# Attentions 0 to 2 of a four-layer model: GpSimd's gated bias and pair bias at other places of its order, and another event that frees the projection's bank

## The chip, the cores and the metric

One NeuronCore of a Trainium2 chip runs the whole program in one launch. The metric is the device time of an execution in microseconds; shown are the times of three runs and one execution taken with the hardware profiler. The engines are named as the profile names them: PE is TensorE (PEld its weight loads), DVE is VectorE, ACT is ScalarE, POOL is GpSimd, SP is SyncE, which only issues DMAs here.

## The reference

Four layers work on x of 16 tiles of 128 tokens by 256 features; each layer adds a gated cross-attention and a gated feed-forward part, each on the layer norm of x:

```python
x = x + jnp.tanh(g_xattn[0]) * _L0_xattn_ref(_layernorm(x, axis=-1), ctx_1024, ctx_1024, ...)
x = x + jnp.tanh(g_ffn[0]) * _L0_ffn_ref(_layernorm(x, axis=-1), ...)
...
x = x + jnp.tanh(g_xattn[3]) * _L3_xattn_ref(...)
x = x + jnp.tanh(g_ffn[3]) * _L3_ffn_ref(...)
```

Attentions 0 to 2 have 16 heads of 16 features and an output bias; attention 1 also adds a pair bias to the scores of each tile and masks them:

```python
scores = jnp.einsum('bhqd,bhkd->bhqk', Q, K)
scores = (scores + relative_time) * scale
scores = jnp.where(attn_mask[:, None, :, :], scores, -jnp.inf)
attn = jax.nn.softmax(scores, axis=-1)
...
return out @ Wout.T + bout
```

The feed-forward parts of layers 0 and 1 are mixtures of experts (the second with two experts a token and a shared one), that of layer 2 a soft mixture, that of layer 3 a lookup of expert rows.

## The kernel before

`SmallAttention` makes attentions 0, 1 and 2. A tile b of 128 tokens is two units, u = 2b and 2b + 1, of eight heads each. Every engine has its own program, a loop over u from 0 to 39 written out by hand (`pe`, `act`, `dve`, `pool`, `sp`), so each engine's order is fixed, and the engines meet only in semaphores.

In unit u TensorE makes the scores for the row maxima (`pe_scores_for_max`, banks 0 and 1, L434 the pair bias and L439), the scores less the maxima of unit u - 1 (`pe_scores_for_exp`, banks 2 and 3, L453 and L457) and the weighted values of unit u - 2 (L480). In some units of the first 23 it also projects queries, keys or values of the next group of four tiles (`behind[u]`, L417 and L408). In an even unit it ends with `pe_out_project` (L491), the output projection of tile b = u/2 - 2; in an odd unit it begins with `c.ln_turn` (L138), the transposes of the next layer norm. In units 0 to 12 it also does the "tail" of the part before: transposes of this attention's own input tiles.

VectorE takes the maxima of unit u (`dve_max`, L610), adds the pair bias for unit u - 1 in attention 1 (`dve_bias`, L620), normalises a tile in odd units (`dve_normalize`, L631 to L636), and in an even unit ends with `dve_out`: x plus gate times the projection, straight out of the bank (`update`, L188), then the statistics of the next layer norm (`ln_stats`, L148 and L150). Two units later it applies that norm (`ln_apply`, L163). In the tail it also adds the mixture's gathered rows to x (L1601) for one or two tiles a unit.

GpSimd adds the gated output bias to x beforehand (L749), so `dve_out` waits for `x_gated`; it makes 1/sqrt(variance) (`ln_power`, L155 and L157), casts queries to bf16 for later groups (`pool_project`, L698), makes the pair bias of a tile from its relative times and mask in eight operations (`pool_pair`, L706 to L711), and in the tails of attentions 1 and 2 issues the gathers of the mixture's output (L1534). Its order in a unit: the pair bias of tile u//2 + 1 (odd u, attention 1), the tail, in an even unit the gated bias and `ln_power` of tile u/2 - 2, then the casts. SyncE reloads the inputs of the pair bias two tiles on, when `pair_biased` says that they were used (`sp_pair`, L762).

Banks 6 and 7 go around by `turn`: each projection, output projection and transpose takes the other one, and TensorE waits (`take`) for the event that its last user named in `freed`. For the output projection that event is the variance of the tile, the last instruction of `ln_stats`.

Of the kernel before, what the change touches and what calls it, by code (L numbers as in the profile page):

```python
# [5 lines left out]
ALU, ACT, AX = mybir.AluOpType, mybir.ActivationFunctionType, mybir.AxisListType  # L6
# [3 lines left out]
B, S, D = 16, 128, 256  # L10
# [181 lines left out]
class Begin:  # L192
# [7 lines left out]
    def pool(self):  # L200
        c, g = self.c, self.c.nc.gpsimd
        for m, value in ((c.ident, 0.0), (c.identb, 0.0), (c.neg_ident, 0.0), (c.ones, 1.0), (c.onesb, 1.0),
                         (c.half_power, -0.5)):
            g.memset(m, value).then_inc(*c.consts.up())
        g.wait_ge(*c.consts.at(6))
        for m, value in ((c.ident, 1.0), (c.identb, 1.0), (c.neg_ident, -1.0)):
            g.affine_select(out=m, in_=m, compare_op=ALU.not_equal, fill=value, base=0,
                            pattern=[[-1, P]], channel_multiplier=1).then_inc(*c.consts.up())
        g.affine_select(out=c.before, in_=c.ones, compare_op=ALU.is_gt, fill=0.0, base=0,
                        pattern=[[1, P]], channel_multiplier=-1).then_inc(*c.consts.up())  # L210
# [80 lines left out]
class SmallAttention:  # L291
# [11 lines left out]
    def __init__(self, c, layer, mask, tail, ahead, limit, earlier=None):  # L303
# [35 lines left out]
        sig = c.named  # L339
# [7 lines left out]
        self.scored, self.maxed = sig("scores_for_max"), sig("row_maxima")  # L347
        self.shifted, self.exped = sig("scores_less_max"), sig("probabilities")
        self.weighed, self.o_kept = sig("values_weighed"), sig("attention_normed")
        self.o_projected = sig("attention_projected")  # L350
        self.gbo_set = sig("gated_output_bias")
        if mask:
            self.pair_loaded = [sig(f"pair_loaded{i}", 16) for i in range(2)]
# [132 lines left out]
    def pe_out_project(self, b):  # L486
        c, t = self.c, self.c.nc.tensor
        i = c.turn((self.layer, "out", b))
        t.wait_ge(*self.o_kept.at(b + 1))
        for x in range(KD):  # L490
            mm = t.matmul(c.banks[i][:, 0:D], self.o_col[b % 2][:, x, :], self.wo[:, x, :], start=x == 0, stop=x == KD - 1)  # L491
        mm.then_inc(*self.o_projected.up())
        c.freed[i] = c.of_tile(c.ln_var, self.s + 1, b)

    def carry_pe(self, g):
        for x in self.carried:
# [142 lines left out]
    def dve_out(self, b):  # L639
        c, v = self.c, self.c.nc.vector  # L640
        i = c.turn_bank[self.layer, "out", b]
        v.wait_ge(*self.o_projected.at(b + 1))
        v.wait_ge(*c.x_gated.at(self.layer * B + b + 1))
        c.update(b, c.banks[i][:, 0:D], self.layer)
        v.wait_ge(*c.vstep.now())
        c.ln_stats(self.s + 1, b)

    def dve_biases(self):
# [41 lines left out]
    def pool_project(self, x):  # L690
# [6 lines left out]
            g.wait_ge(*self.scored.at(2 * (n - 1) * self.group))  # L697
        g.tensor_copy(self.qb4[n % 2][:, m], self.q4[n % 2][:, m]).then_inc(*self.q_rough.up())  # L698

    def pool_pair(self, b):  # L700
        c, g, i = self.c, self.c.nc.gpsimd, b % 2
        g.wait_ge(*self.pair_loaded[i].at(4 * (b // 2 + 1)))
        if b >= 2:
            g.wait_ge(*self.biased.at(4 * (b - 2) + 4))
        for n, (dst, big) in enumerate(((self.r_q[i], BIG / 2), (self.r_k[i], BIG))):
            g.tensor_scalar(self.neg, self.keep[i][n], big, -big, ALU.mult, ALU.add).then_inc(*c.gstep.up())  # L706
            g.tensor_copy(self.kept, self.keep[i][n]).then_inc(*c.gstep.up())
            g.wait_ge(*c.gstep.now())
            g.tensor_tensor(self.rel[i][n], self.rel[i][n], self.kept, ALU.mult).then_inc(*c.gstep.up())
            g.wait_ge(*c.gstep.now())  # L710
            g.tensor_tensor(dst, self.rel[i][n], self.neg, ALU.add).then_inc(*(self.pair_biased if n else c.gstep).up())  # L711
            if n == 0:
                g.wait_ge(*c.gstep.now())
# [12 lines left out]
    def pool(self):  # L726
        c, g, units = self.c, self.c.nc.gpsimd, 2 * B
        self.tail.attention_may_begin(g)
        if not self.carried:
            self.pool_tables()  # L730
        for x in self.first:
            if x[1:] == ("q", 0):
                for k in range(self.group + 2):
                    self.tail.tail_pool(k, 0, self.group)
                if self.mask:
                    self.pool_pair(0)
                self.tail.pool_more()
            self.pool_project(x)
        for u in range(units + 8):
            if self.mask and u < units and u % 2 == 1 and u // 2 + 1 < B:  # L740
                self.pool_pair(u // 2 + 1)
            for k in self.tail_steps(u):
                self.tail.tail_pool(k, self.group, B)
            if u >= 4 and u % 2 == 0 and u // 2 - 2 < B:
                b = u // 2 - 2
                g.wait_ge(*c.of_tile(c.xn_ready, self.s, b))
                if b == 0:
                    g.wait_ge(*self.gbo_set.at(1))
                g.tensor_tensor(c.x[:, b, :], c.x[:, b, :], self.gbo, ALU.add).then_inc(*c.x_gated.up())  # L749
                c.ln_power(self.s + 1, b)  # L750
            for x in self.behind[u]:
                self.pool_project(x)
            self.ahead.ahead_pool(u)
# [1883 lines left out]
```

## Time and profile before

| what | us |
|---|---|
| median of three runs (lowest, highest) | 2296.79 (2296.03, 2297.73) |
| the profiled execution | 2295.61 |
| its span on the core | 2294.4 |
| TensorE busy in the span | 2051.6 (89%) |
| VectorE, ScalarE, GpSimd busy | 1252.2, 738.5, 507.5 |
| attention 0, 1 and 2 lie at about | 24 to 215, 460 to 695, 1010 to 1230 |

Busy time is what an engine's instructions took; idle time is given with the event that ended it. Matmuls are pipelined, so one line's end runs a little into the next line's start. The granted clock is a share of TensorE's full speed of 2.4 GHz; its two levels are 1.2 and 2.4 GHz. A row of a window has its length, then the busy time and the number of instructions of PE, PEld, DVE, ACT and POOL, then the granted clock, the busy share of the DMA engines and what they moved in GB/s.

### The profile page before, as it was taken

The page shows a single profiled execution, that of the slowest core. Times are in us where ns is not written, and L with a number is a line of the kernel's source. Part 1 is how long each engine was busy: PE and PEld are TensorE (multiplying, and loading weights), DVE is VectorE, ACT ScalarE, POOL GpSimd, SP SyncE. Part 2 cuts the span into 40 slices and gives each one's busy share as a digit, 9 for nine tenths or more (in the row PEclk, how much of TensorE's full clock was granted, in tenths as well). Part 3 has the DMA queues.
Part 4 walks back from the last instruction along what each step waited for, and adds up shares of the span by engine and source line. Part 5 has one row for each costly group of instructions (what it writes and reads, how often), then busy time and mean ns, then how long its engine had stood idle before and what let it go on. Part 6 is the DMA issues. An engine that isn't in the chain of part 4 may idle for free.

```text
span 2294.4 us, 39078 instructions
## 1 busy us (share of the span) xinstructions
PE 2051.6 (89%) x15561; PEld 1521.1 (66%) x15561; DVE 1252.2 (55%) x2725; ACT 738.5 (32%) x1481; POOL 507.5 (22%) x739
## 2 busy tenths in 40 slices
PE   7898799968989999986996799989999999998787
PEld 3556688834559999963553366658867776775587
DVE  5565122167784222237667988767724454554586
ACT  3441111134321111123433344222234433332553
POOL 2222200064433100026232332200000000000365
PEclk9998899969998999988998999999999999998799
DMA  2003677411005399931101111573200000000000
GB/s 97 2 2 118 253 287 278 179 48 45 16 8 211 134 327 340 329 126 47 56 2 37 74 74 74 193 300 149 92 1 1 1 1 1 1 20 1 1 18 22
DMA packets 64040, 227.38 MB, mean 99 GB/s; under 512 B 13810, under 2 KB 38898, under 8 KB 48755
## 3 DMA queue, kind: packets, MB, share of 16 engines
q1 hardware_dynamic: 59252, 212.29, 25.7%
q0 software_dynamic: 4608, 12.59, 1.7%
q8 instruction: 125, 2.05, 0.4%
q14 instruction: 55, 0.45, 0.1%
HBM read 183.43 MB, written 41.42 MB: 98 GB/s over the span
## 4 chain that ended last, share of the span: by engine, by line
PE 75%; DVE 11%; issue 5%; POOL 4%; ACT 3%; DMA 2%; SPq 0%; DVEq 0%; POOLq 0%; ACTq 0%
PE bank L1248 14%; PE bank L1262 7%; PE bank L880 5%; PE bank L1835 5%; PE bank L1776 5%; PE bank L457 4%; PE bank L480 4%; PE bank L417 3%; PE bank L138 3%; PE bank L938 3%; PE bank L948 3%; PE bank L873 2%; PE bank L453 2%; PE bank L2231 2%; PE bank L920 1%
## 5 line engine op out<-in xcount | busy, mean ns | idle before, releaser
L1248 PE MATMUL bank<-block_T,expert_w 128*128 128x128 f32 (+1 forms) x2352 | 279.6, 277 | 1.6 <-issue 1.6
L1248 PEld LDWEIGHTS bank<-block_T,expert_w 128*128 128x128 f32 (+1 forms) x2352 | 271.0, 189 | 14.0 <-issue 9.3
L1450 DVE TENSOR_TENSOR hidden<-silu,bank 128x256 f32<-128x256 f32 x202 | 78.5, 389 | 282.9 <-ACT silu L1338 282.7
L155 POOL TENSOR_SCALAR ln_var_eps<-ln_mean_var 128x1 f32<-128x1 f32 x128 | 31.6, 247 | 847.0 <-DVE ln_mean_var L150 846.7
L1338 ACT ACTIVATE silu<-bank 128x256 f32<-128x256 f32 x202 | 72.3, 358 | 403.0 <-PE bank L1248 403.0
L188 DVE SCALAR_TENSOR_TENSOR x_residual<-bank,gates,x_residual 128x256 f32<-128x256 f32 x80 | 38.7, 483 | 225.1 <-PE bank L491 93.3
L1534 POOL DMA_INDIRECT gathered<-sorted_y,pos_int x48 | 48.5, 1011 | 476.0 <-DMA sorted_y<-block_out 464.4
L1262 PE MATMUL bank<-expert_w,hidden 128*128 128x256 f32 (+1 forms) x588 | 141.6, 383 | 0.0
L610 DVE TENSOR_REDUCE row_max<-bank 128x4 bf16<-128x512 f32 x192 | 122.8, 681 | 17.9 <-PE bank L439 17.2
L1723 PE MATMUL bank<-phiT,x_normed_T 128*128 128x512 f32 x256 | 123.0, 625 | 0.0
L138 PE MATMUL bank<-identity,x_normed 128*128 128x128 f32 x256 | 57.1, 311 | 73.2 <-DVE x_normed L163 35.3
L1776 PE MATMUL bank<-x_normed,dispatch 128*128 128x256 f32 x512 | 117.3, 384 | 3.0 <-DVE dispatch L1927 3.0
L558 ACT ACTIVATE probsT<-bank 128x512 f32<-128x512 f32 x128 | 69.5, 595 | 155.8 <-PE bank L457 155.1
L1050 DVE RECIPROCAL recips<-bank 128x512 f32<-128x512 f32 x32 | 107.4, 3357 | 22.0 <-PE bank L938 22.0
L1262 PEld LDWEIGHTS bank<-expert_w,hidden 128*128 128x128 f32 (+1 forms) x588 | 105.0, 190 | 19.0 <-issue 8.1
L457 PE MATMUL bank<-queries_of_one_head,keys_T 64*128 64x512 f32 x384 | 115.3, 679 | 0.0
L1835 PE MATMUL bank<-slot_outputs,combineT 128*128 128x256 f32 x512 | 113.7, 380 | 0.0
L2028 POOL TENSOR_TENSOR slot_logits<-slot_logits,slot_max 128x2048 f32<-128x2048 f32 x16 | 72.4, 4524 | 175.5 <-DVE slot_max L1915 175.5
L1776 PEld LDWEIGHTS bank<-x_normed,dispatch 128*128 128x128 f32 x512 | 97.6, 192 | 18.4 <-issue 4.6
L1039 DVE TENSOR_REDUCE row_max<-bank 128x4 bf16<-128x512 f32 x64 | 41.2, 685 | 119.9 <-PE bank L901 119.9
L1835 PEld LDWEIGHTS bank<-slot_outputs,combineT 128*128 128x128 f32 x512 | 96.6, 191 | 12.5
L138 PEld LDWEIGHTS bank<-identity,x_normed 128*128 128x128 f32 x256 | 32.9, 152 | 108.2 <-issue 51.4
(283 smaller groups left out, 4105.2 us busy)
## 6 DMA issues: line engine op xcount, KB each, us to landing
expert_w<-in_L_experts SPq DMA_DIRECT2D x39, 1536.0 KB, 9.0
expert_w<-in_L_experts SPq DMA_DIRECT2D x23, 2176.0 KB, 8.5
combine_exp_rows<-slot_logits SPq DMA_DIRECT2D x16, 1024.0 KB, 3.8
expert_w<-in_expert_w SPq DMA_DIRECT2D x11, 1024.0 KB, 7.2
dispatch<-combine_exp_rows SPq DMA_DIRECT2D x10, 1024.0 KB, 5.4
block_rows<-sorted_x SPq DMA_DIRECT2D x62, 128.0 KB, 8.5
sorted_y<-block_out SPq DMA_DIRECT2D x62, 128.0 KB, 8.7
slot_logits<-combine_exp_rows SPq DMA_DIRECT2D x6, 1024.0 KB, 4.8
```

The costliest lines, as they stand in the source:

```text
L138: return self.nc.tensor.transpose(out, in_, self.ident)
L457: mm = t.matmul(c.banks[2 + j].rearrange("p (h q) -> p h q", h=4), self.kT[g % 2][r, m, ts], self.q4[g % 2][r, m, :, ts], start=False, sto ...
L480: mm = t.matmul(c.banks[o][32 * j:32 * j + 32, cols], w, self.probs[u % 2][:, j // 2, 2 * (j % 2) + ab, :], start=m == 0 and part == 0 and ...
L610: v.tensor_reduce(self.maxes[u % 2][:, j, :], c.banks[j].rearrange("p (h k) -> p h k", h=4), AX.X, ALU.max).then_inc(*(self.maxed if j els ...
L880: mm = t.matmul(bank[:, 0:self.tok], w[:, k, m * P:(m + 1) * P], src[:, k, g * self.tok:(g + 1) * self.tok], start=k == 0, stop=k == KD - 1)
L1050: v.reciprocal(self.recips, c.banks[5]).then_inc(*c.vstep.up())
L1248: mm = t.matmul(c.banks[o][0:m, at:at + P], w[:, col:col + m], x_in[:, k, :], start=k == 0, stop=k == KD - 1)
L1262: mm = t.matmul(c.banks[o][:, 0:D], self.hid[s % 2][0:m, n, :], w[0:m, col:col + D], start=n == 0, stop=n == self.chunks - 1)
L1450: v.tensor_tensor(self.hid[s % 2][0:m, gr[0]:gr[0] + len(gr), :], self.silu[number % 2][0:m, 0:size].rearrange("p (c t) -> p c t", t=P), c ...
L1723: mm = t.matmul(c.banks[j], c.xnT[:, k, b * P:(b + 1) * P], self.phi[:, k, cs], start=k == 0, stop=k == KD - 1)
L1776: mm = t.matmul(c.banks[o][:, i * D:(i + 1) * D], self.disp[b % self.nd][:, (j + i) * P:(j + i + 1) * P], c.xn[:, b, :], start=b == tiles[ ...
L1835: mm = t.matmul(c.banks[o][:, 0:D], self.combT[b % 2][:, s, :], self.yt[:, s, :], start=s == 0, stop=s == ST - 1)
```

## The change

Three things, all in `SmallAttention`, with the same instructions as before:

- The bank of the output projection is free for TensorE's next use as soon as VectorE's addition (the former L188) has read it; the addition counts on a semaphore of its own, `added`, and the next layer norm's statistics come after that event.
- GpSimd adds the gated bias of tile b at the head of unit 2b + 3, ahead of that unit's tail; it was in unit 2b + 4, behind that unit's tail.
- GpSimd makes the pair bias of tile u//2 + 1 in the even unit, behind the tail and ahead of `ln_power` and the casts; it was at the head of the odd unit after it.

```diff
-        c.freed[i] = c.of_tile(c.ln_var, self.s + 1, b)
+        c.freed[i] = self.added.at(b + 1)
...
-        c.update(b, c.banks[i][:, 0:D], self.layer)
-        v.wait_ge(*c.vstep.now())
+        v.scalar_tensor_tensor(c.x[:, b, :], c.banks[i][:, 0:D], c.gates[:, self.layer:self.layer + 1], c.x[:, b, :],
+                               ALU.mult, ALU.add).then_inc(*self.added.up())
+        v.wait_ge(*self.added.at(b + 1))
         c.ln_stats(self.s + 1, b)
...
+    def pool_output_bias(self, b):
+
+        c, g = self.c, self.c.nc.gpsimd
+        g.wait_ge(*c.of_tile(c.xn_ready, self.s, b))
+        if b == 0:
+            g.wait_ge(*self.gbo_set.at(1))
+        g.tensor_tensor(c.x[:, b, :], c.x[:, b, :], self.gbo, ALU.add).then_inc(*c.x_gated.up())
...
         for u in range(units + 8):
-            if self.mask and u < units and u % 2 == 1 and u // 2 + 1 < B:
-                self.pool_pair(u // 2 + 1)
+            if u >= 3 and u % 2 == 1 and u // 2 - 1 < B:
+                self.pool_output_bias(u // 2 - 1)
             for k in self.tail_steps(u):
                 self.tail.tail_pool(k, self.group, B)
+            if self.mask and u < units and u % 2 == 0 and u // 2 + 1 < B:
+                self.pool_pair(u // 2 + 1)
             if u >= 4 and u % 2 == 0 and u // 2 - 2 < B:
-                b = u // 2 - 2
-                g.wait_ge(*c.of_tile(c.xn_ready, self.s, b))
-                if b == 0:
-                    g.wait_ge(*self.gbo_set.at(1))
-                g.tensor_tensor(c.x[:, b, :], c.x[:, b, :], self.gbo, ALU.add).then_inc(*c.x_gated.up())
-                c.ln_power(self.s + 1, b)
+                c.ln_power(self.s + 1, u // 2 - 2)
```

## Rows read from the trace of the kernel before

**Rows 1.** Windows, attentions 2, 0, 1: us, PE, PEld, DVE, ACT, POOL, PEclk.
```profile
1010.00:1230.00 220.00, 174.28 (x1912) 101.84 (x1910) 138.15 (x264) 83.54 (x162) 92.73 (x126) 0.92 0.12 40
24.00:215.00 191.00, 170.21 (x1956) 108.47 (x1956) 113.81 (x218) 69.50 (x129) 46.47 (x85) 0.95 0.03 8
460.00:695.00 235.00, 191.76 (x1991) 110.75 (x1991) 170.88 (x320) 78.56 (x136) 113.18 (x233) 0.87 0.11 29
```

**Rows 2.** Waits of the whole span: us in total, times, longest us.
```profile
DVE x_residual L188 <- POOL x_residual L749: 25.6, 7, 5.1
...
PE bank L138 <- DVE ln_mean_var L150: 19.9, 9, 6.7
...
PE bank L434 <- POOL bias_kq L711: 11.9, 6, 2.4
```

**Rows 3.** Timeline, attention 0, units 5 to 7: start, us, instructions, [idle before <-releaser].
```profile
62.01 1.89 POOL L698 CAST es_of_one_head_bf<-queries_of_one_head 128x2048 bf16<-128x2048 f32 x1 [5.35 <-ACT queries_of_one_head L544]
...
65.53 0.48 DVE L188 SCALAR_TENSOR_TENSOR x_residual<-bank,gates,x_residual 128x256 f32<-128x256 f32 x1 [4.54 <-POOL x_residual L749]
...
66.75 0.69 PE L138 MATMUL bank<-identity,x_normed 128*128 128x128 f32 x2 [3.18 <-DVE ln_mean_var L150]
```

**Rows 4.** Timeline, attention 1, units 6 to 9.
```profile
527.17 0.48 DVE L188 SCALAR_TENSOR_TENSOR x_residual<-bank,gates,x_residual 128x256 f32<-128x256 f32 x1 [2.86 <-POOL x_residual L749]
...
528.39 0.69 PE L138 MATMUL bank<-identity,x_normed 128*128 128x128 f32 x2 [4.11 <-DVE ln_mean_var L150]
...
533.50 1.29 DVE L620 TENSOR_TENSOR probsT<-bank,bias_kq 128x512 f32<-128x512 f32 x2 [1.69 <-PE bank L457]
...
542.70 0.44 PE L138 MATMUL bank<-identity,x_normed 128*128 128x128 f32 x2 [2.93 <-DVE ln_mean_var L150]
```

**Rows 5.** Timeline, TensorE, attention 1: unit 16, and L457 in unit 28.
```profile
588.22 0.65 PE L434 MATMUL bank<-bias_qk,identity_bf 128*128 128x512 bf16 x2 [2.44 <-POOL bias_kq L711]
...
590.31 1.97 PE L457 MATMUL bank<-queries_of_one_head,keys_T 64*128 64x512 f32 x4
...
659.70 1.13 PE L457 MATMUL bank<-queries_of_one_head,keys_T 64*128 64x512 f32 x4
```

**Rows 6.** Timeline, attention 1, one tile of the last group (units 26 to 28).
```profile
652.47 0.48 DVE L188 SCALAR_TENSOR_TENSOR x_residual<-bank,gates,x_residual 128x256 f32<-128x256 f32 x1 [0.78 <-PE bank L491]
...
654.69 0.30 POOL L706 TENSOR_SCALAR neg<-keep 128x128 f32<-128x128 uint8 x1
...
655.07 1.29 DVE L620 TENSOR_TENSOR probsT<-bank,bias_kq 128x512 f32<-128x512 f32 x2 [0.25 <-PE bank L457]
...
658.28 0.60 PE L434 MATMUL bank<-bias_qk,identity_bf 128*128 128x512 bf16 x2 [2.25 <-POOL bias_kq L711]
...
659.26 1.29 DVE L610 TENSOR_REDUCE row_max<-bank 128x4 bf16<-128x512 f32 x2
...
660.88 1.29 DVE L620 TENSOR_TENSOR probsT<-bank,bias_kq 128x512 f32<-128x512 f32 x2 [0.33 <-PE bank L457]
...
662.94 0.48 DVE L188 SCALAR_TENSOR_TENSOR x_residual<-bank,gates,x_residual 128x256 f32<-128x256 f32 x1 [0.78 <-PE bank L491]
```

**Rows 7.** Timeline, attention 2, units 4 to 7.
```profile
1060.41 1.03 PE L491 MATMUL bank<-wo,attn_outT 128*128 128x256 f32 x4
...
1065.18 0.48 DVE L188 SCALAR_TENSOR_TENSOR x_residual<-bank,gates,x_residual 128x256 f32<-128x256 f32 x1 [4.57 <-POOL x_residual L749]
...
1067.82 1.84 DVE L163 TENSOR_SCALAR x_normed<-x_residual,ln_mean_var,ln_rstd 128x256 f32<-128x256 f32 x1
...
1069.81 0.41 PE L138 MATMUL bank<-identity,x_normed 128*128 128x128 f32 x2 [1.05 <-DVE x_normed L163]
...
1070.92 0.40 PE L439 MATMUL bank<-keys_bf,_of_one_head_bf 64*128 64x128 bf16 x8 [0.70 <-DVE row_max L610]
...
1082.18 0.69 PE L138 MATMUL bank<-identity,x_normed 128*128 128x128 f32 x2 [6.66 <-DVE ln_mean_var L150]
```

**Rows 8.** Line L163, whole span: count, duration min/median/max in ns, first and last start.
```profile
L163 DVE TENSOR_SCALAR x_normed<-x_residual,ln_mean_var,ln_rstd x128: 379/404/2062, 10.0 to 2096.8; 128x256 f32<-128x256 f32 x128
```

More of the change, by code:

```diff
@@ L349, in __init__ @@
         self.weighed, self.o_kept = sig("values_weighed"), sig("attention_normed")
-        self.o_projected = sig("attention_projected")
+        self.o_projected, self.added = sig("attention_projected"), sig("attention_added")
         self.gbo_set = sig("gated_output_bias")
```

## The prediction

> **What bounds the kernel now.** I read the windows of the three attentions first. TensorE is busy 170 of 191 us in attention 0, 192 of 235 in attention 1 and 174 of 220 in attention 2 [rows 1]; VectorE comes second and gets near it in attention 1 (171). So time lies where TensorE stands still, and, in attention 1, where VectorE does. Next the table of waits, to see which stalls end on something that the change touches [rows 2]: TensorE's transposes wait 19.9 us for the layer norm's variance (9 times), its pair-bias matmuls 11.9 us for GpSimd (6 times), and VectorE's addition 25.6 us for GpSimd's gated bias (7 times). These are not three sums to add: the third often feeds the first. The timeline around each of them tells which.
>
> In unit 6 of attention 0 [rows 3] GpSimd sits in the cast of the queries, which had waited for ScalarE; the tail and the gated bias of tile 1 are queued behind it. VectorE waits 4.54 us for that bias, adds, takes statistics, and only then is the bank free for TensorE, which stood 3.18 us. The same chain stands in attention 1 (2.86 us on VectorE, 4.11 on TensorE [rows 4]) and in attention 2, where GpSimd issues gathers as well (6.66 on TensorE [rows 7]). After such a stall the granted clock falls to its lower level for some us: the transpose takes 0.69 us behind the long stalls and 0.44 behind the shorter one at 542.70 [rows 3, 4], L457 takes 1.97 in unit 16 and 1.13 in unit 28 [rows 5].
>
> In the last group of attention 1 nothing is projected, and a tile repeats every 662.94 - 652.47 = 10.47 us [rows 6]. TensorE waits 2.25 us a tile for the pair bias. But VectorE's next maxima at 659.26 have no idle time before them: they were held by VectorE's own work, not by that wait. VectorE's idle time in a tile is 0.78 + 0.25 + 0.33 = 1.36 us, so its work is 9.1 us. It is the bound there, nearly.
>
> **The change part by part.** No instruction is added or removed; the semaphore of the addition replaces another on the same instruction, and the same wait stands ahead of the statistics. I cost that at nothing, between -0.1 and +0.1 us for each of 48 tiles, mostly under TensorE's work.
>
> *The bank.* TensorE resumes after the addition instead of after statistics and variance. In the chain of rows 3 the addition ends at 66.01 and TensorE starts at 66.75; 0.06 us for the semaphore leaves at most 0.68. Three of the nine waits [rows 2] are only about 0.3 us long and go whole; six lose about 0.65: some 4.8 us alone.
>
> *The gated bias.* It moves ahead of one unit's tail and of the casts of the odd unit. It needs x normed by this attention, done long before, so it waits for nothing; what is queued behind it is delayed by its own 0.7 us or so. In tails that are behind, in attention 2, that shifts two tiles' `ln_power` and gathers by 0.7 us; VectorE needs them a unit or more later. If that cover were gone it would cost 0.7 us twice. VectorE's addition then waits for the projection or for its own order:
> - Attention 0: TensorE was free at 66.75 - 3.18 = 63.57, so the projection, which it did before, had ended by 63.4. Addition 63.4 to 63.9, TensorE from 63.95: 2.8 us. The work behind it no longer runs at the low clock: 0.69 to 0.44 [rows 3, 4] on some 3 us of work, 1.3. The two later waits for the variance (about 1 and 0.3 us) lose 0.9. Together 5.0.
> - Attention 1: VectorE was free at 527.17 - 2.86 = 524.31. Addition there, TensorE from 524.85 instead of 528.39: 3.5. VectorE then runs on without its wait of 1.69 at 533.50, which was for L457 at the low clock; from there it is the bound until 542, so the addition of tile 2 comes 5 to 5.5 us sooner, and TensorE restarts another 0.65 sooner than that. With part of the slow group after 542.70 I take 6.5, plus 0.3 for the next short wait: 6.8.
> - Attention 2: the addition of tile 0 goes to the end of its projection, 1060.41 + 1.03 = 1061.44, 3.7 us sooner [rows 7]; VectorE's next work then no longer meets the cast (1.84 us for L163 against a median of 0.40 [rows 8]), and TensorE's waits of 1.05 and 0.70 go. The projection of tile 1, over by about 1075 (TensorE was free at 1082.18 - 6.66 = 1075.52, one transpose behind it), ends at about 1073.2. Addition 0.5 on, TensorE from 1073.8 instead of 1082.18: 8.4. Low clock and the two later waits: 1.6 net, as VectorE is then late by about 1. Together 10.0.
>
> *The pair bias.* It now starts when the even unit's `dve_bias` is over; that wait is new in effect, and behind it on GpSimd stand `ln_power`, the casts and the next gated bias. In the tile of rows 6 the pair began at 654.69 and TensorE could start at 658.28: 3.6 us. One unit earlier `dve_bias` ends at about 660.88 + 1.29 - 10.47 = 651.7, so the pair ends near 655.4, before TensorE arrives at 658.28 - 2.25 = 656.03. `ln_power` follows at about 656.3, and its reader L163 stands just ahead of the maxima of 659.26, so at 658.86; without the idle 0.78 and 0.25 between, that is 657.8: 1.5 us to spare. SyncE's reloads follow the pair and only come earlier; they have a tile's time.
> - Last group: TensorE's 2.25 goes, and what is late next is VectorE. The gain is its idle time, 1.36 a tile, over four tiles, and a little in the tile before: 5.6. Not 4 x 2.25 = 9.
> - Unit 16: TensorE's 2.44 goes, the group behind it runs at full clock (L457 alone 1.97 to 1.13, the group 1.3), and the 0.3 of unit 18 goes: 4.1; TensorE bounds the units after that, so it stays.
>
> The sum: 5.0 + (6.8 + 4.1 + 5.6) + 10.0 = 31.5 us. The profiled execution is 2295.61 (span 2294.4 and 1.2 around it), 1.2 under the median of the runs, so 2296.8 - 31.5 = 2265.3 on their scale. From below: without anything for the clock (1.3, 1.3 and about 4 in the two tails) and with half of the last group's 5.6, it is 22. From above: with TensorE's whole 9 in the last group and all of its nine waits gone, about 38.
>
> What speaks against it: a long cast on GpSimd and VectorE's normalising hold each other up; L163 took up to 2.06 us against a median of 0.40 [rows 8], beside L698 [rows 7]. The pair now runs beside other VectorE work. The row at 655.07 [rows 6] lies wholly beside a pair and takes 1.29, as long as the one at 660.88 with no pair beside it, so I charge nothing. The Trainium skill, Advanced Engine Details and Errata, VectorE Performance Modes, says that GpSimd shares VectorE's second port, so that GpSimd's instructions and VectorE's two-port ones block each other. By that rule an L163 beside the pair would wait for one of its operations, some 0.5 us by estimate from the 0.30 us of the first [rows 6]: 13 tiles, 6 us, so 2271. The trace agrees as far as L163 beside the cast goes.
>
> **The rivals.**
> - *Only part comes through.* Behind each removed stall another wait stands: ScalarE's query copies, the gathers, VectorE itself. For it: TensorE also waits for L163 and the maxima in attention 2 [rows 7]. Against it: after the tails TensorE runs almost without idle time in attention 0. Then only half of attentions 1 and 2's early gains and of the last group's: 5 + 3.4 + 4.1 + 2.8 + 5 = 20, less 4 for the clock: 16 us, 2281.
> - *It does nothing.* The stalls in the tails are ended by an event that is merely named last, and VectorE bounds the last group as it is: only the bank's 4.8 and less, inside 0.2%: about 2294.
> - *Slower.* GpSimd's pair holds VectorE in its new place, beside the addition, the statistics and the maxima. If VectorE stood for the whole 3.6 us at each of the 13 moved pairs (the first ones keep their place), that is 47 us against a gain of 31.5: 2312. It decides once VectorE loses over 2.4 us a pair. Against it: the unstretched row at 655.07.
>
> **How the numbers follow.** Forecast 0.70, part 0.18, nothing 0.06, slower 0.06. The likeliest is 2265. Range 2257 to 2283: the bounds above (2296.8 - 38 = 2259 and - 22 = 2275) widened by 2 us below for clock phases, and upwards over the part case. About 0.2% (4.6 us) is what a measurement of this kernel can tell from no change: faster 0.90, same 0.05, slower 0.05, the small gains of "nothing" falling on either side of it.
>
> **What would show it.** Right: no wait of the addition for GpSimd's bias; the transposes' waits for the addition under 1 us except near 536; a tile of the last group at 9.1 to 9.2 us with VectorE without idle time, and no wait of the maxima for TensorE; attention 2 shorter by 10, attention 1 by 16, attention 0 by 5. Wrong: L163 or the statistics stretched beside the pair; `ln_power` later than the normalising, with VectorE waiting for ln_rstd; a fall of the clock at new places; or TensorE's waits now ended by ScalarE's copies.

## The result and the profile after

The changed kernel takes 2255.06 us (median of four runs, 2253.42 to 2260.48) beside 2296.41 for the kernel before: a ratio of 0.9824, interval 0.9806 to 0.9841, or 41 us less. The second measurement (e1_again, below) gives 0.9819 (0.9805 to 0.9832). The sign was forecast. The time was not: 2265 was forecast, and 2255 lies 2 us under the low end of the range.

The first profiled execution is the longest of its four runs (2260.48, span 2259.2), so beside the profile of the kernel before (span 2294.4) its trace holds 35 us of the gain; that of e1_again (span 2255.9) holds 38.5. The windows run from the start of an attention's first output projection (L491) to that of its last; attentions 0, 1, 2, columns as in [rows 1]. The kernel before:

```profile
50.77:206.43 155.66, 140.01 (x1705) 89.05 (x1704) 94.09 (x169) 60.15 (x110) 37.47 (x61) 0.97 0.01 2
506.39:690.16 183.77, 157.81 (x1759) 93.48 (x1758) 139.09 (x247) 64.92 (x112) 80.59 (x169) 0.94 0.08 22
1060.41:1216.03 155.62, 132.19 (x1654) 80.33 (x1652) 101.37 (x180) 63.50 (x124) 56.94 (x79) 0.98 0.08 28
```

The changed kernel, first profile:

```profile
52.14:199.85 147.71, 135.88 (x1706) 85.69 (x1704) 93.84 (x169) 60.08 (x110) 37.45 (x61) 0.99 0.01 2
499.63:663.45 163.82, 151.68 (x1759) 91.36 (x1758) 137.19 (x247) 64.26 (x112) 79.26 (x168) 0.98 0.09 25
1037.35:1183.25 145.90, 131.04 (x1654) 80.12 (x1652) 100.53 (x179) 63.45 (x124) 53.67 (x75) 0.99 0.08 29
```

They are 8.0, 20.0 and 9.7 us shorter. Of attention 1's 20 us, 6.1 are TensorE's busy time: the same matmuls at a higher granted clock (0.98 against 0.94). The waits that answer to [rows 2], whole span of the changed kernel:

```profile
DVE x_residual L644 <- PE bank L491: 98.1, 38, 6.8
...
POOL neg L715 <- DVE probsT L620: 36.3, 9, 7.2
...
PE bank L138 <- DVE x_residual L644: 3.9, 6, 1.3
PE bank L434 <- POOL bias_kq L720: 3.4, 4, 1.2
```

VectorE's addition (now L644) waits for GpSimd's bias no more. TensorE waits 3.9 us for the addition, where it waited 19.9 for the variance, and 3.4 instead of 11.9 for the pair bias. The wait that the change adds, GpSimd's pair for `dve_bias` (36.3 us), holds nobody up for long. The places of [rows 3], [rows 4] and [rows 7] in the changed kernel, one timeline row or two of attentions 0, 1 and 2 each:

```profile
64.76 0.48 DVE L644 SCALAR_TENSOR_TENSOR x_residual<-bank,gates,x_residual 128x256 f32<-128x256 f32 x1 [2.39 <-PE bank L491]
...
65.30 0.44 PE L138 MATMUL bank<-identity,x_normed 128*128 128x128 f32 x2 [0.36 <-DVE x_residual L644]
...
516.87 0.44 PE L138 MATMUL bank<-identity,x_normed 128*128 128x128 f32 x2 [0.49 <-DVE x_residual L644]
...
528.42 0.44 PE L138 MATMUL bank<-identity,x_normed 128*128 128x128 f32 x2 [1.32 <-DVE x_residual L644]
...
1041.06 1.84 DVE L163 TENSOR_SCALAR x_normed<-x_residual,ln_mean_var,ln_rstd 128x256 f32<-128x256 f32 x1
...
1052.07 0.44 PE L138 MATMUL bank<-identity,x_normed 128*128 128x128 f32 x2 [0.36 <-DVE x_residual L644]
```

TensorE's 3.18, 4.11 and 6.66 us have become 0.36, 0.49 and 0.36, and the transposes behind them take 0.44 instead of 0.69. The meeting of L163 with the cast (1.84 us) is still there in this execution.

### The profile page after: what moved, and what is told of

Same layout as the page of the kernel before. It is cut to its first block, busy times and chain, and to the rows that moved or that the text cites. A ratio compares the mean times of both kernels' runs of the same rounds, so it can differ in the third digit from the quotient of the medians.

```text
span 2259.2 us, 39078 instructions
## 1 busy us (share of the span) xinstructions
PE 2043.3 (90%) x15561; PEld 1516.9 (67%) x15561; DVE 1249.3 (55%) x2725; ACT 738.0 (33%) x1481; POOL 506.9 (22%) x739
## 4 chain that ended last, share of the span: by engine, by line
PE 75%; DVE 12%; issue 5%; ACT 3%; POOL 2%; DMA 1%; SPq 0%; DVEq 0%; POOLq 0%; ACTq 0%
PE bank L1254 15%; PE bank L1268 7%; PE bank L886 6%; PE bank L1841 5%; PE bank L1782 5%; PE bank L457 4%; PE bank L480 4%; PE bank L417 3%; PE bank L138 3%; PE bank L944 3%; PE bank L954 3%; PE bank L879 3%; PE bank L453 2%; PE bank L2237 2%; PE bank L926 1%
## 5 line engine op out<-in xcount | busy, mean ns | idle before, releaser
L1254 PEld LDWEIGHTS bank<-block_T,expert_w 128*128 128x128 f32 (+1 forms) x2352 | 272.0, 189 | 14.2 <-issue 9.3
L610 DVE TENSOR_REDUCE row_max<-bank 128x4 bf16<-128x512 f32 x192 | 122.8, 681 | 13.8 <-PE bank L439 12.9
L1782 PE MATMUL bank<-x_normed,dispatch 128*128 128x256 f32 x512 | 115.6, 380 | 3.0 <-DVE dispatch L1933 3.0
L457 PE MATMUL bank<-queries_of_one_head,keys_T 64*128 64x512 f32 x384 | 113.0, 666 | 0.0
L1782 PEld LDWEIGHTS bank<-x_normed,dispatch 128*128 128x128 f32 x512 | 96.4, 190 | 17.9 <-issue 4.6
L2237 PE MATMUL bank<-identity,xpert_weight_parts 128*128 128x128 f32 x512 | 74.2, 314 | 24.8 <-POOL xpert_weight_parts L2522 24.8
```

Source lines behind the costliest of these rows:

```text
L457: mm = t.matmul(c.banks[2 + j].rearrange("p (h q) -> p h q", h=4), self.kT[g % 2][r, m, ts], self.q4[g % 2][r, m, :, ts], start=False, sto ...
L610: v.tensor_reduce(self.maxes[u % 2][:, j, :], c.banks[j].rearrange("p (h k) -> p h k", h=4), AX.X, ALU.max).then_inc(*(self.maxed if j els ...
L1254: mm = t.matmul(c.banks[o][0:m, at:at + P], w[:, col:col + m], x_in[:, k, :], start=k == 0, stop=k == KD - 1)
L1782: mm = t.matmul(c.banks[o][:, i * D:(i + 1) * D], self.disp[b % self.nd][:, (j + i) * P:(j + i + 1) * P], c.xn[:, b, :], start=b == tiles[ ...
L2237: mm = t.matmul(bank[:, k * P:(k + 1) * P], self.prod[b % 2][:, h, k * P:(k + 1) * P], self.c.ident, start=h == 0, stop=h == QH - 1)
```

## The experiments

In all of them the lengths of the three attentions, first projection to last, tell more than the whole time. An interval is the time from one output projection (L491) to the next, 15 in each attention. Ratios are to the kernel before, measured beside them.

| kernel | us | ratio (interval) | attention 0 | 1 | 2 |
|---|---|---|---|---|---|
| before | 2299.65 | 1 | 155.7 | 183.8 | 155.6 |
| e2_bank | 2290.88 | 0.9963 (0.995 to 0.9977) | 151.7 | 183.7 | 154.3 |
| e3_gate | 2293.86 | 0.9971 (0.996 to 0.9981) | 151.2 | 194.2 | 145.6 |
| e4_pair | 2289.18 | 0.9951 (0.9937 to 0.9964) | 155.6 | 174.7 | 155.1 |
| e5_gate_behind | 2274.96 | 0.9898 (0.9882 to 0.9915) | 151.4 | 178.6 | 146.0 |
| e6_gate_fill | 2283.7 | 0.9935 (0.9918 to 0.9951) | 152.0 | 185.0 | 145.6 |
| e7_no_pair | 2281.82 | 0.993 (0.9914 to 0.9947) | 149.0 | 189.4 | 144.8 |
| e8_no_bank | 2266.2 | 0.9861 (0.9844 to 0.9877) | 151.7 | 167.7 | 145.6 |
| e1_again | 2257.78 | 0.9819 (0.9805 to 0.9832) | 148.9 | 163.7 | 144.3 |

e5 to e8 had a kernel before of 2298.4 beside them, the others one of 2299.65.

### e1_again: the same kernel once more

> The changed kernel again, for a second profile. Theory: its time is 2255 us as before, 41 us under the kernel before, and the 5 us between the first profiled execution (2260.5) and the others lie in stretches at the lower granted clock between the stages: the stretch from the first gathers of mixture 1 to attention 2's first projection took 51.7 us at a clock of 0.70 there and 48.9 us at 0.79 in the kernel before. Then a profile of an execution near 2255 shows some 49 us there and the three attentions the same as in the first profile within 1 us each (149, 165 and 147 us from the first projection to the last). Rival: the change itself costs 2.8 us at the start of attention 2 (the gated bias of tile 0 now stands ahead of a tail on GpSimd); then the stretch is 51 to 52 us again.

It came near the theory: attentions 0 and 1 within 1.2 us of the first profile, attention 2 1.6 us shorter (L163 meets no cast at tile 0 here), and the stretch that the expectation names takes 50.0 us. From attention 1's last projection to attention 2's first it takes 372.1 us, where the first profile has 373.9 and the kernel before 370.3. The moved bias isn't what sets this stretch: 372.2 in e4_pair without it, 370.8 in e7_no_pair with it. So two executions of one program differ by some 3 us. The cast beside L163 is 1.6 of them, but 1.9 lie ahead of attention 0's first projection (52.14 us against 50.26), where the granted clock is 1.00 in both; what differs there is open.

### e2_bank, e3_gate, e4_pair: one part alone

All three are shown against the kernel before. In each the addition also counts on `added`; only e2_bank frees the bank by it.

e2_bank:

```diff
-        c.freed[i] = c.of_tile(c.ln_var, self.s + 1, b)
+        c.freed[i] = self.added.at(b + 1)
```

> Only the bank of the projection is free at the addition instead of at the variance; the gated bias and the pair bias stay where they were. By the prediction 4.8 us gain (six waits lose 0.65, three of 0.3 go), so a ratio of 0.9979. Rival, that the excess of the whole over the forecast (41 against 31.5) sits in the bank, because it lets TensorE run on at places where no wait for the variance showed: 12 us or more, 0.995 and less.

e3_gate:

```diff
+            if u >= 3 and u % 2 == 1 and u // 2 - 1 < B:
+                self.pool_output_bias(u // 2 - 1)
             if self.mask and u < units and u % 2 == 1 and u // 2 + 1 < B:
                 self.pool_pair(u // 2 + 1)
...
-                g.tensor_tensor(c.x[:, b, :], c.x[:, b, :], self.gbo, ALU.add).then_inc(*c.x_gated.up())
-                c.ln_power(self.s + 1, b)
+                c.ln_power(self.s + 1, u // 2 - 2)
```

> Only GpSimd's gated bias is moved a unit ahead; the bank is freed by the variance and the pair bias stays in the odd unit. By the prediction the tails of the three attentions give 5.0 + 6.8 + 10.0 = 21.8 us, of which the bank's part is about 4, so 18 us and a ratio of 0.992. Rival, that it is here that the forecast was too small (the two attentions' tails gained 8.0 + 9.2 in the first comparison, attention 2 9.7): 24 us or more, 0.9895 and less. Second rival, that the bias gives little without the bank, as the variance still holds TensorE: under 12 us.

e4_pair:

```diff
-            if self.mask and u < units and u % 2 == 1 and u // 2 + 1 < B:
-                self.pool_pair(u // 2 + 1)
             for k in self.tail_steps(u):
                 self.tail.tail_pool(k, self.group, B)
...
+                self.pool_output_bias(u // 2 - 2)
+            if self.mask and u < units and u % 2 == 0 and u // 2 + 1 < B:
+                self.pool_pair(u // 2 + 1)
```

> Only GpSimd's pair bias moves to the even unit, behind the gated bias in its old place. By the prediction 4.1 (unit 16) + 5.6 (last group) = 9.7 us, ratio 0.9958; TensorE no longer waits for the pair in units 16 to 30 and a tile of the last group takes 9.1 us instead of 10.47. Rival, by the traces of the two kernels (a tile of the last group at 8.8 us, 2.5 us more at units 20 and 21): 13 to 14 us, 0.994. Second rival, that only the three parts together give it, because the gated bias between the pair and the normalising holds VectorE's addition: under 6 us. If the three parts alone add up to about 41, the terms were mis-sized; if they add up to 31 or less, the parts help each other.

8.8, 5.8 and 10.5 us less: 25 together, where the whole gives 42. The bank gave more than its 4.8 by the median, and between two profiled executions (spans 2294.4 and 2289.6) just that. The pair gave what was forecast. The gated bias missed its 18, and the table says where: attentions 0 and 2 gain 4.5 and 10.0, attention 1 loses 10.5. In e3_gate, a tile of the last group on GpSimd and TensorE:

```profile
641.42 0.73 POOL L707 TENSOR_TENSOR x_residual<-x_residual,gated_bo 128x256 f32<-128x256 f32 x1
642.23 0.30 POOL L715 TENSOR_SCALAR neg<-keep 128x128 f32<-128x128 uint8 x1
...
645.30 0.45 POOL L720 TENSOR_TENSOR bias_kq<-rel,neg 128x128 f32<-128x128 f32 x1
...
645.81 1.03 PE L434 MATMUL bank<-bias_qk,identity_bf 128*128 128x512 bf16 x2 [2.93 <-POOL bias_kq L720]
...
648.28 2.08 PE L457 MATMUL bank<-queries_of_one_head,keys_T 64*128 64x512 f32 x4
```

The gated bias stands ahead of the pair and delays it by its 0.73 us. TensorE's wait grows from 2.25 [rows 6] to 2.93, and behind it TensorE runs at half clock: L457 takes 2.08 us against 1.13 [rows 5]. Three of the last four full intervals take 13.8 to 14.1 us instead of 10.47, one 11.16.

### e5_gate_behind and e6_gate_fill: is it the place, is it the clock

e5, on e3_gate (in e6 the order is e3_gate's again):

```diff
-            if u >= 3 and u % 2 == 1 and u // 2 - 1 < B:
-                self.pool_output_bias(u // 2 - 1)
             if self.mask and u < units and u % 2 == 1 and u // 2 + 1 < B:
                 self.pool_pair(u // 2 + 1)
+            if u >= 3 and u % 2 == 1 and u // 2 - 1 < B:
+                self.pool_output_bias(u // 2 - 1)
```

> The gated bias a unit ahead, as in e3_gate, but behind the pair bias of the odd unit instead of ahead of it; nothing else changed. In e3_gate attention 1 grew from 183.8 to 194.2 us between its first and its last projection, while attentions 0 and 2 gained 4.5 and 10.0. Theory: the 0.73 us of the gated bias delays each pair bias, TensorE's wait for it grows from 2.25 to 2.93 us, and behind the longer wait the granted clock falls, so a tile of the last group takes 14.0 us instead of 10.47. Then here a tile of the last group is back at 10.47, attention 1 keeps the early gain (about 6 us) and takes 177 to 179 us, and the whole about 2279. Rival: the earlier gated bias costs in attention 1 by itself (it holds VectorE up beside the maxima, or the addition, sooner done, displaces other work of VectorE); then the last group stays near 14 us a tile and the whole near 2294.

e6:

```diff
         if self.mask and m == 0:
+            if b in (8, 12, 13, 14, 15):
+                c.take(0, 1)
+                for _ in range(6):
+                    t.matmul(c.banks[0].rearrange("p (h k) -> p h k", h=4), c.identb,
+                             c.identb[:, None, :].to_broadcast([P, 4, P]), start=True, stop=True, skip_group_check=True)
             t.wait_ge(*self.pair_biased.at(b + 1))
```

> e3_gate with work added and none taken away: ahead of TensorE's wait for the pair bias of tiles 8 and 12 to 15 of attention 1 stand six 128x512 matmuls into bank 0, whose result is overwritten. They take some 1.8 us of each wait (by the 0.59 us of two such rows in the trace). Theory, that the granted clock and not the wait itself makes a tile of e3_gate's last group 3.5 us longer: with TensorE busy in the wait the clock stays up, and a tile takes 10.5 to 11.3 us instead of 14.0; the whole about 12 us faster than e3_gate, some 2282. Rival, that the pair bias sets the period by itself (the chain from VectorE's addition of the bias to the next pair bias is longer by its wait): no change, 14.0 a tile, or a little more by the added work, 2294 and above.

The theories held, e6's at two thirds of its size. One row of 0.73 us put behind the pair instead of ahead of it is worth 0.9898 against 0.9971: 17 us of 2298. With e5 in place of e3 the parts add up: 8.8 + 23.4 + 10.5 = 42.7, the whole 41.9. In attention 1 alone they do so only with the clock: e2, e5 and e4 shorten it by 0.1, 5.1 and 9.0, 14.2 us together, the whole by 20; but e2 and e5 each have two tiles of 12 us in the last group (below), worth 3.0 and 3.1.

And e6, which only adds work, is 8 us faster than e3_gate by the ratios; its attention 1 is 9.3 us shorter. A tile of its last group on TensorE:

```profile
638.00 1.47 PE L433 MATMUL bank<-identity_bf 128*128 128x512 bf16 x6
641.01 0.60 PE L439 MATMUL bank<-bias_qk,identity_bf 128*128 128x512 bf16 x2 [1.54 <-POOL bias_kq L725]
642.42 1.13 PE L462 MATMUL bank<-queries_of_one_head,keys_T 64*128 64x512 f32 x4
```

The pair bias comes as late as in e3_gate, the wait is filled by half, L457 (L462 here) is back at 1.13, and the tile takes 11.1 to 11.3 us, in one case 12.65. 10.47 + 0.7 is 11.2: the delay itself costs 0.7 us a tile, the clock up to 2.9.

The wait alone doesn't decide it. In e2_bank the last group's waits are of one length, and TensorE keeps the clock behind some and not behind others:

```profile
643.22 0.61 PE L434 MATMUL bank<-bias_qk,identity_bf 128*128 128x512 bf16 x2 [2.23 <-POOL bias_kq L720]
644.64 1.13 PE L457 MATMUL bank<-queries_of_one_head,keys_T 64*128 64x512 f32 x4
...
653.68 0.60 PE L434 MATMUL bank<-bias_qk,identity_bf 128*128 128x512 bf16 x2 [2.24 <-POOL bias_kq L720]
655.10 1.85 PE L457 MATMUL bank<-queries_of_one_head,keys_T 64*128 64x512 f32 x4
```

Two of its tiles there take 12.04 and 11.91 us, which eats the 3.1 that the bank gains in attention 1's first tiles; e5_gate_behind has two such as well (11.94 and 12.06).

The Trainium skill, "TensorE: Matmul & The Clock Gate", section "HAM oscillation — how this bites in real kernels", describes loops that wait once a round and so start each round at half clock, paying the return every time. e3_gate's last group is such a loop and agrees: three of its tiles take 13.8 us or more. The fourth, behind a wait as long (2.94 us), keeps the clock: L457 takes 1.13 us and the tile 11.16.

### e7_no_pair and e8_no_bank: two parts together

Each is the whole change with one of the diffs above undone (in e7 the pair stands in the odd unit behind the gated bias).

> The whole change without its pair bias, which stays in the odd unit behind the gated bias: bank and gated bias together. Alone they gave 8.8 and 5.8 us. Theory (the late pair bias costs attention 1 its clock): attention 1 about 191 us (e3_gate's 194.2 less some 3 in its first units), attentions 0 and 2 as in the whole change (148.5 and 145), the whole about 2287. Rival, that the parts help each other through the bank (with the bank free early TensorE does its work ahead of the pair and the last group doesn't lose its clock): a tile of the last group 10.5 us, the whole 2274 or less.

> The whole change without the bank, which is again freed by the variance: gated bias and pair bias together. Alone they gave 5.8 and 10.5 us, 16.3 as a sum. Theory (the pair bias in the even unit takes from the gated bias its only cost): 10.4 us of loss in attention 1 go, so attention 0 takes 151, attention 1 166 to 168, attention 2 145.5 us, and the whole about 2264, 35 us faster than the kernel before. Rival, additive parts: 2283. The bank is then worth what is left to the whole change: about 6 us by the theory.

e8 is as the theory had it: 32 us less, attention 1 at 167.7, and the bank is worth 10 us to the whole by the ratios (0.9861 to 0.9819). e7 lies between: attention 1 at 189.4, not 191, and the whole 5 us below forecast. Its waits for the pair are all 2.95 to 3.15 us in the last group, yet two tiles take 12.8 us with L457 at 2.08 and two 11.17 with L457 at 1.13. So the late pair costs there too, but the size is a matter of where the clock falls.

### e10_twice and e11_sums_on_act: is VectorE the bound of the last group

e10_twice, on the whole change, in attention 1:

```diff
             v.tensor_scalar(self.recips, sums, 1e-30, None, ALU.max).then_inc(*c.vstep.up())
             v.wait_ge(*c.vstep.now())
+            v.tensor_scalar(self.recips, self.recips, 1e-30, None, ALU.max).then_inc(*c.vstep.up())
+            v.wait_ge(*c.vstep.now())
```

> The whole change with one row of VectorE's work in attention 1 done twice: the maximum of the sums with 1e-30 (0.41 us, once a tile), the second one from its own result. Theory, that VectorE is the bound of attention 1's last group now (8.74 to 8.85 us a tile, no idle time): a tile there takes 0.4 to 0.5 us longer, 9.15 to 9.35, and the tiles ahead of the last group, where TensorE is the bound, stay within 0.1 us (12.41, 8.05, 11.99). Rival, that TensorE (8.23 us busy in such a tile) and its waits for the pair bias set the period: 8.75 to 8.9 as before.

This is a single run, 2262.65 us; what counts are the intervals in its trace. The added row takes 0.29 us, not 0.41, and with the hand-over 0.33 (VectorE, e10_twice):

```profile
637.39 0.29 DVE L633 TENSOR_SCALAR recips<-recips 128x256 f32<-128x256 f32 x1
637.72 1.75 DVE L636 RECIPROCAL recips<-recips 128x256 f32<-128x256 f32 x1
...
642.56 0.47 DVE L646 SCALAR_TENSOR_TENSOR x_residual<-bank,gates,x_residual 128x256 f32<-128x256 f32 x1
```

Projections of the last group follow each other after 9.43, 8.75 and 8.84 us in e1_again and after 9.76, 9.08 and 9.07 here: 0.33, 0.33 and 0.23 more, all of the row. VectorE is the bound. 12.41 and 8.05 stay (8.08); 11.99, which I had put down to TensorE, becomes 12.32, and the 7.78 behind the last group 8.34.

e11_sums_on_act takes that row away from VectorE instead (`act_sums` is new, ahead of the exponentials in odd units):

```diff
+    def act_sums(self, b):
...
+        a.wait_ge(*self.weighed.at(2 * b + 2))
+        if b:
+            a.wait_ge(*self.o_kept.at(b))
+        a.activation(self.recips, c.banks[4 + b % 2][:, KD * P:2 * KD * P], ACT.Identity, bias=c.tiny[:, 0:1]).then_inc(*self.summed.up())
...
-        v.wait_ge(*self.weighed.at(2 * b + 2))
+        v.wait_ge(*(self.summed.at(b + 1) if self.mask else self.weighed.at(2 * b + 2)))
...
-            v.tensor_scalar(self.recips, sums, 1e-30, None, ALU.max).then_inc(*c.vstep.up())
-            v.wait_ge(*c.vstep.now())
```

> The whole change, and the row that e10_twice doubled taken from VectorE: in attention 1 ScalarE adds 1e-30 to the sums (one row a tile, where VectorE took the maximum with 1e-30), and VectorE's reciprocal waits for that instead of for TensorE. Theory, with VectorE as the bound of the last group: its 0.45 us a tile (0.41 and the wait behind it) go, a tile of the last group takes 8.3 to 8.4 us instead of 8.74 to 8.85, down to TensorE's own 8.23; the other places where VectorE bounds (7.78, 11.99) lose up to 0.4 each; 2 to 4 us in all, 2254. Rival: ScalarE's row is late (it stands ahead of the exponentials in ScalarE's order, and each of its results costs a hand-over), so that VectorE waits for it in each tile and TensorE for the exponentials: 8.8 or more a tile, 2258 and above.

2258.12 us, 0.9823 (0.981 to 0.9836): no difference from the change. VectorE's additions of the last group follow each other after 8.49, 8.98 and 8.49 us; in two tiles the reciprocal waits 0.25 us for ScalarE. It saves 0.12 us a tile on average, which the time doesn't show.

### e9_fill: the clock around the starts of attentions 1 and 2

On the whole change, six places like this one, for the lengths see the expectation:

```diff
+            if self.layer and u == 5:
+                self.pe_fill((0, 8, 4)[self.layer], 0)
             for k in self.tail_steps(u):
                 self.tail.tail_pe(k, self.group, B)
```

> The whole change, and matmuls without use (128x512, result overwritten) in TensorE's longest waits around the starts of attentions 1 and 2: 26 and 18 ahead of the first transposes (waits of 10.25 and 6.76 us for x_normed in e1_again), 12 and 18 ahead of unit 1 (waits of 5.12 and 6.70 us for row_max), 8 and 4 ahead of unit 5's transpose (3.53 and 2.01 us for the query copies). Nothing else changes. Theory, that the granted clock is what these waits cost beyond themselves: in e1_again the work behind them runs at half clock for 7 to 9 us at a time (L417 takes 1.19 us a row there, 0.59 or 0.70 elsewhere); with TensorE busy in the waits it stays up, some 3 us for each attention's start and 1 for unit 5, 6 to 8 us in all, 2250. Rival, that these stretches are set by VectorE and the gathers, so that a faster TensorE only waits longer: within 2 us of 2257. Second rival: the added matmuls themselves run into the time at which their waits end, or the clock falls later instead: slower, 2260 and above.

2257.36 us, 0.9816 (0.9803 to 0.9829): the first rival's time, but not its mechanism. At unit 5 of attention 1 the filling did what it should. TensorE in e1_again, then in e9_fill:

```profile
504.35 0.44 PE L138 MATMUL bank<-identity,x_normed 128*128 128x128 f32 x2 [3.53 <-ACT queries_of_one_head L544]
...
506.23 2.08 PE L457 MATMUL bank<-queries_of_one_head,keys_T 64*128 64x512 f32 x4
```

```profile
498.76 1.89 PE L499 MATMUL bank<-identity_bf 128*128 128x512 bf16 x8
501.20 0.44 PE L138 MATMUL bank<-identity,x_normed 128*128 128x128 f32 x2 [0.56 <-ACT queries_of_one_head L557]
...
502.89 1.13 PE L457 MATMUL bank<-queries_of_one_head,keys_T 64*128 64x512 f32 x4
```

The stretch to the next projection takes 12.58 us instead of 15.40. But the last stretch of attention 1, with the router's 128x8 matmuls in it, takes 12.76 instead of 10.90. Windows of e9_fill there:

```profile
646.00:650.00 4.00, 3.31 (x42) 1.94 (x42) 3.93 (x7) 1.20 (x3) 0.00 (x0) 1.00 0.00 0
650.00:655.00 5.00, 4.92 (x58) 4.72 (x58) 3.32 (x6) 0.30 (x2) 1.48 (x3) 0.77 0.01 3
655.00:660.00 5.00, 5.00 (x25) 5.00 (x25) 0.00 (x0) 0.00 (x0) 0.00 (x0) 0.50 0.00 0
```

The clock is at its lower level with TensorE busy for 5.00 of 5.00 us. The kernel before shows the same at the router of attention 0: in the last interval there TensorE is busy 11.42 of 11.42 us at a granted clock of 0.70.

Beside e1_again the stretch ahead of attention 1's first projection is 2.1 us shorter (298.5 from attention 0's last, not 300.6), and the one behind unit 5 2.8. The last stretch of attention 1 is 1.9 longer, that up to attention 2 1.3, and what follows attention 2 1.7. So TensorE did more than wait longer, and the gain was given back elsewhere. In this one profile the clock won at a stage's start was lost at its end; whether the one brings the other is open.

## Why the prediction was right in sign and too small

- *The waits.* Right. The addition's wait for GpSimd is gone everywhere, and TensorE's waits for it are 0.36, 0.49 and 0.36 us where they were forecast under 1. The exceptions are 1.32 at 528 (foreseen, near 536 on the old scale) and 1.02 at tile 2 of attention 2.
- *Attention 0, forecast 5.0.* Its first intervals gain 4.14 (13.14 to 9.00), 0.68 and 0.54, so 5.4. Another 2.6 (1.4 in e1_again) come in the last one, where the router's matmuls ran at a higher clock (0.91 and 0.80 after 0.70). That was not in the sum.
- *Attention 1, first tiles, forecast 6.8.* **Mis-sized**: 9.6 in e1_again (15.40 + 10.71 + 13.76 + 12.83 against 16.53 + 15.50 + 16.94 + 13.37). The chain up to tile 2 was nearly right: counted from tile 1's projection the addition comes 5.7 us sooner, where 5 to 5.5 was forecast, and TensorE 6.4. Too small was the "part of the slow group after 542.70", for which the 6.5 leaves some 0.4 to 0.8: the whole group runs at full clock now and takes 1.6 us less. Before, then e1_again:

```profile
541.50 0.47 DVE L188 SCALAR_TENSOR_TENSOR x_residual<-bank,gates,x_residual 128x256 f32<-128x256 f32 x1
...
544.45 2.08 PE L457 MATMUL bank<-queries_of_one_head,keys_T 64*128 64x512 f32 x4
```

```profile
528.05 0.47 DVE L644 SCALAR_TENSOR_TENSOR x_residual<-bank,gates,x_residual 128x256 f32<-128x256 f32 x1
...
530.25 1.13 PE L457 MATMUL bank<-queries_of_one_head,keys_T 64*128 64x512 f32 x4
```

  It goes with the wait ahead of the group: 1.32 us here, but 2.39 in e8_no_bank and 2.01 in e10_twice, and there part of the group is at half clock again (third interval 16.35 and 15.97, not 13.76). 1.1 of the 9.6 is in the first interval, whose length differs by as much with no relation to the change (16.55 in e8_no_bank, 15.35 in e3_gate).
- *Unit 16, forecast 4.1.* Right: 4.3 (12.07 + 12.28 against 8.05 + 11.99).
- *The last group, forecast 5.6.* The mechanism was right, as e10_twice shows: VectorE, without idle time, sets the tile. The size was not: 8.75 to 8.85 us a tile, not 9.1. e1_again:

```profile
634.77 0.41 DVE L163 TENSOR_SCALAR x_normed<-x_residual,ln_mean_var,ln_rstd 128x256 f32<-128x256 f32 x1
635.10 1.28 DVE L610 TENSOR_REDUCE row_max<-bank 128x4 bf16<-128x512 f32 x2
636.29 1.27 DVE L620 TENSOR_TENSOR probsT<-bank,bias_kq 128x512 f32<-128x512 f32 x2
637.49 0.47 DVE L644 SCALAR_TENSOR_TENSOR x_residual<-bank,gates,x_residual 128x256 f32<-128x256 f32 x1
637.73 0.30 POOL L715 TENSOR_SCALAR neg<-keep 128x128 f32<-128x128 uint8 x1 [3.77 <-DVE probsT L620]
...
638.56 1.27 DVE L610 TENSOR_REDUCE row_max<-bank 128x4 bf16<-128x512 f32 x2
639.74 1.29 DVE L620 TENSOR_TENSOR probsT<-bank,bias_kq 128x512 f32<-128x512 f32 x2
...
641.33 0.60 PE L434 MATMUL bank<-bias_qk,identity_bf 128*128 128x512 bf16 x2 [0.62 <-POOL bias_kq L720]
```

  Without a wait between them, VectorE's rows overlap by some 0.1 us (1.28 us from 635.10, the next one at 636.29). So a wait that goes takes its overlap with it: three waits, 1.36 + 0.3 us. With the tile before (10.54 to 8.05) the group gains 6.9, and loses 0.8 in its last interval. Unlike the forecast, the pair is not ready before TensorE, which still waits 0.5 to 1.0 us for it there, but VectorE has no idle time behind these waits.
- *Attention 2, forecast 10.0.* 9.7 and 11.3 in the two profiles. L163 beside the cast, which I had gone, is gone in the second only. So the forecast was 1.3 low, and that the first profile comes so near to it is luck.
- *The port.* L163 lies beside a pair at six places of e1_again and takes 0.38 to 0.61 us there, as at four places of the kernel before; in the last group the pair begins after it. It was stretched beside other rows of GpSimd: 1.84 us beside the cast in the first profile, and in e1_again 0.67 beside the gated bias (1060.57) and 1.04 beside L1671 (1139.74). The VectorE rows at 638.56 and 639.74 lie beside a pair and take 1.27 and 1.29, as without one. They read a bank; L163 doesn't. The page that the prediction names, "Advanced Engine Details and Errata" of the Trainium skill, "VectorE Performance Modes", counts only operations between SBUF tiles among the two-port ones that process twice as much a cycle; e10_twice's row agrees, 0.29 us from SBUF against 0.41 from the bank (L631).
- *The sum and its bounds.* 31.5 forecast, 38.5 between the profiled executions with e1_again. By the medians it is 41: the kernel before was profiled at 2295.61 and measured at 2299.65 beside e1_again, so some 3 us are in no pair of profiles. **The step that failed** is the 6.8 for attention 1's first tiles, which measured 9.6, and with it the bound "From above: with TensorE's whole 9 in the last group and all of its nine waits gone, about 38", the range's low end. It let the stalls vary and held the granted clock at a few half-clock groups. The clock stayed up in more places, in attention 1's first tiles above all. The other misses are smaller: attention 0 gave 1.7 more, most of it at the router's matmuls, which were charged at nothing; attention 2 1.3; unit 16 and the last group 0.7; all outside the three attentions 0.4.
- *Outside the attentions.* About 2 us come after attention 2: its last projection to the end takes 1075.0 to 1077.6 us in the seven profiles with the early bank, 1077.2 to 1079.0 in the six without. Between e8_no_bank and e1_again 1.7 of them are one group of matmuls (L1782) at a higher clock; the cause is open. In e1_again as much is lost in the stretches between the attentions.
- *The rivals.* "Only part" and "nothing" fell with the waits. "Slower" was about VectorE held by the pair, which didn't happen. The mechanism that did threaten was not on the list: GpSimd's own order, with the gated bias ahead of a pair that TensorE waits for. The change escapes it because it moves both. e3_gate, the same step without the other, loses 10.5 us in attention 1.

## What to carry to other kernels

When work is moved ahead in an engine's queue, ask first what stands behind it there and who waits for that: 0.73 us of bias ahead of the pair cost up to 3.6 us a tile, and behind it left TensorE's wait at the 2.24 us of e2_bank, where it isn't moved. Price a TensorE wait with the group behind it at both clock levels, and let the range hold both, as equal waits of 2.2 us kept the clock in one tile and lost it in the next. And when a bound passes to an engine, take its period from its rows laid end to end with their overlaps, not from the old period less its idle time.

## What I had not expected

- Adding matmuls without use made e3_gate 8 us faster (e6_gate_fill), while the same trick around the stage starts (e9_fill) brought nothing in all.
- The clock lay at its lower level over 5 us in which TensorE was busy throughout, at the router's 128x8 matmuls (e9_fill, 655 to 660), and at attention 0's router in the kernel before its mean was 0.70 over 11.42 us of busy time.
- Three parts of one change gave 25 us apart and 42 together; the missing 17 were one row's place in GpSimd's order (e5_gate_behind).
